# Attention's norm factor by one sum and one power on GpSimd, the third block's sum ahead of the clip, and the output projection ahead of the second transposes

## The chip, the core and the metric

The kernel runs on one core of one Trainium2 chip. The number that counts is the device time of one execution in microseconds (us), the median over the runs. Engines are called PE (TensorE, matrix products), DVE (VectorE), ACT (ScalarE), POOL (GpSimd) and SP (SyncE, which only issues DMAs here). Each works through its own list of instructions in order, and they wait for each other at semaphores.

## The reference

One transformer block on x of 32 x 64 tokens with 256 features: x + attention(norm(x), ctx), then x + mixture of experts(norm(x)). What the change touches lies in the attention, cut here to that:

```python
q = _fp8_linear_pertensor(ln_out, wq, wq_scale, q_in_scale).reshape(b, s, g, hpg, d)
q = _ln(q, qln_w, qln_b)          # likewise k, qx, kx; d = 128
core = _gqa(q, k, v)              # softmax(q k^T / sqrt(d)) v, 64 tokens per sequence
xout = _gqa(qx, kx, vx)           # keys and values from the context
cat = jnp.concatenate([core, xout], axis=-1)
catq = _div_clamp_fp8(cat, proj_smooth)
return jnp.einsum('bsi,oi->bso', catq, wproj) * (proj_in_scale * proj_w_scale)
def _ln(x, w, b):
    mu = jnp.mean(x, axis=-1, keepdims=True)
    var = jnp.mean(jnp.square(x - mu), axis=-1, keepdims=True)
    return (x - mu) * jax.lax.rsqrt(var + EPS) * w + b
```

16 query heads and 8 key heads of 128 features stand for each of the two attentions. The mean over a head is taken out of the weights ahead of the loop, so what is left of `_ln` at run time is a sum of squares, a factor `rstd` and a product.

## The kernel before, in words

The launch has three stretches: a first block that loads and splits the weights (to about 82 us), the attention (82 to 748 us), and the experts (to the end). The change lies in the attention, but for two small DVE instructions in the first block, in `context_scale_end`, where the constant of the norm is prepared.

The attention works on units N = 4 i + r: i is one of 16 tiles of 128 tokens, and r = 0 to 3 a quarter of the heads (r = 0, 1: self-attention; r = 2, 3: attention to the context). A unit has four projections of 512 columns, c = 0 (keys), 1 and 2 (queries), 3 (values). Units are pipelined over slots: in slot N each engine runs through a fixed list of steps, each on the unit N + `ahead`. The lists, written out by hand, are the arguments of `run_slots` at the end of the block, and a loop over i = 1 to 14 runs four slots a round; the slots of i = 0 and 15 are unrolled and hold the filling and the draining of the pipeline. Here a slot is called by its r: slot 1 is the one with r = 1 in the loop. The unit that is projected is three ahead, so in slots 1 and 2 it is one of self-attention (all four projections have 4 matmuls) and in slots 3 and 0 one of the context (c = 0 and 3 have 6).

How one unit passes through the engines, with the names of the steps:

- PE `pe_project(c)` (line 547) into one of two banks `b_pj`; ACT `act_raw(c)` squares it into `sq` (line 615) and copies it to `raw` (line 617), for the values only a copy.
- DVE `dve_squares(c)` (line 663) sums the squares of each head into `ssq`; POOL `pool_rstd(0)` for the keys and `pool_rstd(1)` for both blocks of queries makes `rstd` in four instructions (lines 751, 755, 758, 762); DVE `dve_norm(c)` (line 674) multiplies `raw` by it into `nrm`.
- PE `pe_transpose(c)` (line 563) into the one bank `b_tr`; ACT `act_tev(c)` (line 633) evicts it as `kT` or `qT`. `pe_transpose(1)` and `(2)` wait, beside their `nrm`, for the eviction of the one before.
- PE `pe_scores` (line 573); DVE `dve_max` (line 683, `mx`), `dve_sub` (line 690); ACT `act_exp`; DVE `dve_sum`, `dve_recip`, `dve_prob`; PE `pe_probT`, ACT `act_ptev`, PE `pe_values` (line 592).
- DVE `dve_cat` (line 712), `dve_clip` (line 721), `dve_round` (line 727) make `catq`; PE `pe_out` (line 602) adds the output projection of the unit into `b_acc`; with the last quarter of a tile DVE runs `dve_residual` (line 734) and `dve_stats`, which falls into slot 1.
- ACT also runs `act_weight_squares` (line 648), 30 times a square of an expert's weight piece over 1024 columns, which serves the experts later. It stands in slots 1 and 3 for i up to 14, behind `act_tev(2)` and ahead of `act_raw(2)`.

The order on PE in a slot is: scores, transposes 0, projections 0 and 1, transposes 1, `pe_probT`, `pe_values`, transposes 2, projection 2, `pe_out`, projection 3. On ACT: `act_tev(0)`, `act_exp`, `act_raw(0)`, `act_raw(1)`, `act_tev(1)`, `act_ptev`, `act_tev(2)`, `act_weight_squares`, `act_raw(2)`, `act_raw(3)`. On DVE the order is that of the removed line in the diff below.

Of the kernel before, what the change touches and what calls it, by code (L numbers as in the profile page):

```python
# [5 lines left out]
F32 = mybir.dt.float32  # L6
# [11 lines left out]
P = 128  # L18
# [46 lines left out]
def build(nc, x, ctxT, cols, w_all, wprojT,  # L65
# [4 lines left out]
    with ExitStack() as top:  # L70
        def sb(name, shape, dt, stack=top):
            return stack.enter_context(nc.sbuf_tensor(name, shape, dt))
# [31 lines left out]
        def rstd3(pool, n, tiles):  # L104
# [16 lines left out]
        wproj = sb("wproj", [P, KP, H], F16, attn)  # L121
        unit = sb("unit", [P, 5], F32, attn)
        unit2 = sb("unit2", [P, 5], F32, attn)
        rsm = sb("rsm", [P, KP], F32, attn)
        cout = sb("cout", [P, 1], F32, attn)

# [3 lines left out]
                 "small_done st_done t_done ssum_done stot_done sstep sinv_done wsq4_done csum_done ctot_done wscale_done n2_done tr_done ctx_step "  # L130
                 "ctxh_done xh_done lnt_done raw_done proj_done norm_done tev_done sub_done sc_done pn_done "
                 "ptev_done pt_done cev_done pv_done catq_done x1_done po_done ssq_done sq_done exp_done rs_done "
                 "mx_done sum_done rc_done clip_done pool_var pool_ve pool_pw ve3 rs3 rw_in zero_set xbuf_zero "
                 "iota_done a_done ones_set before_set mv3_done n3_done xT_done t3_done router_done both_done "
                 "rank_done xl_done gap_done egap_done route_step st3_done xn_done xnh_done scattered wl_done "
                 "wsc_step wsc_done wh_done al_done x2_done us_done sg_done ah_done ys_done "
# [21 lines left out]
        with ExitStack() as ph:  # L158
# [93 lines left out]
            def _(dve):  # L252
# [86 lines left out]
                def context_scale_end():  # L339
                    dve.wait_ge(s["ctot_done"], 1)  # L340
                    dve.tensor_scalar(half2[:, :], b_sum[:, 4:6], 0.5, TINY * TINY, ALU.mult, ALU.max).then_inc(s["ctx_step"], 1)
                    dve.wait_ge(s["ctx_step"], 1)
                    dve.tensor_scalar(shift2[:, :].bitcast(U32), half2[:, :].bitcast(U32), 1, None, ALU.logical_shift_right)\
                        .then_inc(s["ctx_step"], 1)
                    dve.wait_ge(s["ctx_step"], 2)
                    dve.tensor_scalar(root2[:, :].bitcast(U32), shift2[:, :].bitcast(U32), EXPONENT, None, ALU.bitwise_and)\
                        .then_inc(s["ctx_step"], 1)
                    dve.wait_ge(s["ctx_step"], 3)
                    dve.tensor_scalar(npow[:, :], root2[:, :], ROOT_UP, None, ALU.mult).then_inc(s["ctx_step"], 1)
                    dve.wait_ge(s["ctx_step"], 4)  # L350
                    dve.reciprocal(ninv[:, :], npow[:, :]).then_inc(s["ctx_step"], 1)
                    dve.scalar_tensor_tensor(unit[:, 4:5], npow[:, 0:1], 1 / (CTOP * CTOP), npow[:, 1:2], ALU.mult, ALU.mult)\
                        .then_inc(s["ctx_step"], 1)
                    dve.wait_ge(s["ctx_step"], 6)
                    dve.tensor_scalar(nsc[:, :], ninv[:, :], CTOP, None, ALU.mult).then_inc(s["ctx_step"], 1)
                    dve.wait_ge(s["ctx_step"], 7)
                    for a in (8, 14):
                        dve.tensor_copy(wscale[:, :, a:a + 2], nsc[:, 0:1].unsqueeze(2).to_broadcast([P, KT, 2]))
                    dve.scalar_tensor_tensor(unit2[:, :], unit[:, :], 1 / D, unit[:, :], ALU.mult, ALU.mult)\
                        .then_inc(s["wscale_done"], 1)  # L360

                statistics(0)
                statistics(1)
# [109 lines left out]
        with ExitStack() as ph:  # L473
# [1 line left out]
            sq = sb("sq", [P, 2, BANK], F32, ph)  # L475
            ssq = sb("ssq", [P, 2, NN, HC], F32, ph)
            var = sb("var", [P, 2, NN, HC], F32, ph)
            vareps = sb("vareps", [P, 2, NN, HC], F32, ph)
            root = sb("root", [P, 2, NN, HC], F32, ph)
            rstd = sb("rstd", [P, 2, NN, HC], F32, ph)  # L480
            nrm = sb("nrm", [P, NN, BANK], F32, ph)
            kT = sb("kT", [P, 2, GU, P], F32, ph)
# [124 lines left out]
            def act_raw(c):  # L607
                def step(act, i, r):
                    N = 4 * i + r
                    act.wait_ge(s["proj_done"], 4 * N + c + 1)  # L610
                    bk = b_pj[c % 2][:, :]
                    if c < NN:
                        m = NN * N + c
                        after(act, "ssq_done", m - 1)
                        act.activation(sq[:, (r * NN + c) % 2, :], bk, ACT.Square).then_inc(s["sq_done"], 1)  # L615
                        after(act, "norm_done", m - 2 * NN + 1)
                        act.activation(raw[:, r % 2, c, :], bk, ACT.Copy).then_inc(s["raw_done"], 1)  # L617
                    else:
                        after(act, "pv_done", N - 3)
                        dst = flat(v[:, r, :, :])  # L620
                        j = JV if r < 2 else 4
                        act.activation(dst, bk, ACT.Copy, scale=unit[:, j:j + 1]).then_inc(s["raw_done"], 1)
                return step
# [119 lines left out]
            def pool_rstd(q):  # L743
                def step(pool, i, r):
# [4 lines left out]
                    shape = [P, (NN - 1) if q else 1, HC]  # L749
                    pool.wait_ge(s["ssq_done"], NN * N + (NN if q else 1))  # L750
                    pool.tensor_tensor(var[:, r % 2, c, :], ssq[:, r % 2, c, :],  # L751
                                       unit2[:, j:j + 1].unsqueeze(2).to_broadcast(shape), ALU.mult)\
                        .then_inc(s["pool_var"], 1)
                    pool.wait_ge(s["pool_var"], e)
                    pool.tensor_tensor(vareps[:, r % 2, c, :], var[:, r % 2, c, :],
                                       epsc[:, 0:1].unsqueeze(2).to_broadcast(shape), ALU.add).then_inc(s["pool_ve"], 1)
                    pool.wait_ge(s["pool_ve"], e)
                    pool.tensor_tensor(root[:, r % 2, c, :], vareps[:, r % 2, c, :],  # L758
                                       neghalf[:, 0:1].unsqueeze(2).to_broadcast(shape), ALU.pow).then_inc(s["pool_pw"], 1)
                    pool.wait_ge(s["pool_pw"], e)  # L760
                    after(pool, "norm_done", NN * (N - 2) + (NN if q else 1))
                    pool.tensor_tensor(rstd[:, r % 2, c, :], root[:, r % 2, c, :],  # L762
                                       unit[:, j:j + 1].unsqueeze(2).to_broadcast(shape), ALU.mult)\
                        .then_inc(s["rs_done"], 1)
                return step

            @block.tensor
            def _(pe):
                run_slots(pe, [(1, pe_scores), (2, pe_transpose(0)), (3, pe_project(0)), (3, pe_project(1)), (2, pe_transpose(1)), (0, pe_probT), (-1, pe_values), (2, pe_transpose(2)), (3, pe_project(2)), (-2, pe_out), (3, pe_project(3))])

            @block.scalar
            def _(act):
# [2 lines left out]
            @block.vector  # L775
            def _(dve):
                def early():
                    dve.wait_ge(s["st3_done"], EARLY)
                    moments(dve, range(EARLY))

                run_slots(dve, [(1, dve_max), (1, dve_sub), (2, dve_norm(1)), (2, dve_norm(2)), (3, dve_squares(0)), (3, dve_squares(1)), (1, dve_sum), (1, dve_recip), (1, dve_prob), (-1, dve_cat), (-1, dve_clip), (-1, dve_round), (3, dve_squares(2)), (3, dve_norm(0)), (-2, dve_residual), (-2, dve_stats)], early)
                dve.wait_ge(s["st3_done"], NT)

            @block.gpsimd
# [814 lines left out]
```

## Time and profile before

| | |
|---|---|
| median of 3 runs (lowest, highest) | 1147.91 us (1146.26, 1147.92) |
| profiled execution, its own time | 1147.35 us |
| its span in the trace | 1145.6 us |
| mean granted PE clock | 0.943 of 2.4 GHz |
| busy share of the span: PE, DVE, ACT, POOL | 87%, 73%, 62%, 37% |
| attention | 82 to 748 us |

The profiled execution took 1147.35 us: its span of 1145.6 us and 1.75 us around it. A busy PE is not PE at its peak, as matmuls are pipelined.

### The profile page before, as it was taken

What the parts mean: (1) busy time and instruction counts of PE and PEld (TensorE: products, weight loads), DVE (VectorE), ACT (ScalarE), POOL (GpSimd) and SP (SyncE); (2) the same over time, 40 slices, a digit from 0 to 9 for tenths busy, and PEclk for the clock granted to TensorE, in tenths of its full rate; (3) what the DMA queues carried; (4) which work ended last, traced back from release to release, by engine and by line L of the source; (5) the groups of instructions that cost most, each with busy time, mean ns of one, the idle gap of its engine ahead of it and who ended that gap; (6) DMA issues with size and microseconds to landing.
All of it is one profiled execution on the core that took longest, in us unless ns stands there. A gap on an engine that the chain in (4) does not pass through costs nothing. (4 is left out here: it accounts for less than half of the span.)

```text
span 1145.6 us, 23540 instructions
## 1 busy us (share of the span) xinstructions
PE 993.2 (87%) x7206; PEld 695.2 (61%) x7207; DVE 834.8 (73%) x1592; ACT 716.0 (62%) x1223; POOL 420.9 (37%) x657
## 2 busy tenths in 40 slices
PE   1557999999999999999999999858999789999980
PEld 1444666766666766766666677654556446666650
DVE  6566888898888898888888889878766633444434
ACT  5967777777777777777777777454554444445540
POOL 3104444444444444444444444200877101222120
PEclk8559999999999999999999999968999989999995
DMA  9244110100101000010000100032444141000006
GB/s 279 46 93 166 38 38 19 37 18 18 37 18 37 18 21 34 18 37 18 28 27 18 37 18 18 1 129 93 140 145 153 61 138 61 28 27 23 27 27 229
DMA packets 31201, 69.34 MB, mean 61 GB/s; under 512 B 5216, under 2 KB 15200, under 8 KB 30784
## 3 DMA queue, kind: packets, MB, share of 16 engines
q1 hardware_dynamic: 23712, 52.25, 13.8%
q0 software_dynamic: 6304, 14.57, 4.8%
q10 hardware_dynamic: 1152, 2.10, 0.5%
q8 instruction: 18, 0.29, 0.1%
q14 instruction: 15, 0.12, 0.0%
HBM read 57.60 MB, written 16.55 MB: 65 GB/s over the span
## 5 line engine op out<-in xcount | busy, mean ns | idle before, releaser
L758 POOL TENSOR_TENSOR root<-vareps,neghalf 128x4 f32<-128x4 f32 (+1 forms) x128 | 169.0, 1321 | 10.0
L751 POOL TENSOR_TENSOR var<-ssq,unit 128x4 f32<-128x4 f32 (+1 forms) x128 | 50.1, 391 | 315.5 <-DVE ssq L663 315.5
L547 PE MATMUL b_pj<-w_hi,xq 128*128 128x512 f16 x384 | 147.1, 383 | 6.3 <-PEq L158 6.3
L563 PE MATMUL b_tr<-ident,nrm 128*128 128x128 f32 x768 | 120.3, 279 | 35.9 <-ACT qT L633 17.4
L547 PE MATMUL b_pj<-w_lo,xq 128*128 128x512 f16 x384 | 147.1, 383 | 0.0
L663 DVE TENSOR_REDUCE ssq<-sq 128x4 f32<-128x512 f32 x192 | 128.5, 682 | 15.6 <-ACT sq L615 15.5
L674 DVE TENSOR_TENSOR nrm<-raw,rstd 128x512 f32<-128x512 f32 x192 | 126.4, 686 | 16.2 <-POOL rstd L762 14.5
L573 PEld LDWEIGHTS b_sc<-kT,qT 128*128 128x128 f32 x1024 | 124.3, 192 | 9.3 <-ACT qT L633 0.3
L563 PEld LDWEIGHTS b_tr<-ident,nrm 128*128 128x128 f32 x768 | 85.3, 145 | 73.3 <-DVE nrm L674 42.4
L573 PE MATMUL b_sc<-kT,qT 128*128 128x64 f32 x1024 | 121.3, 272 | 0.0
L615 ACT ACTIVATE sq<-b_pj 128x512 f32<-128x512 f32 x192 | 113.1, 589 | 10.0 <-PE b_pj L547 9.5
L633 ACT ACTIVATE qT<-b_tr,col 128x512 f32<-128x512 f32 x128 | 100.9, 788 | 23.5 <-PE b_tr L563 23.4
L617 ACT ACTIVATE raw<-b_pj 128x512 f32<-128x512 f32 x192 | 114.5, 597 | 0.0
L633 ACT ACTIVATE kT<-b_tr,col 128x512 f32<-128x512 f32 x64 | 49.7, 777 | 94.1 <-PE b_tr L563 94.1
L1330 POOL DMA_INDIRECT ybuf<-xg,goes x39 | 37.4, 959 | 190.0 <-ACT xg L1431 190.0
L1484 DVE SCALAR_TENSOR_TENSOR ea<-b_eu,uu,esg 128x512 f32<-128x512 f32 x39 | 29.3, 751 | 87.7 <-ACT esg L1416 87.7
L712 DVE TENSOR_TENSOR cat<-b_o,rsm 128x512 bf16<-128x512 f32 x128 | 82.0, 682 | 2.0 <-PE b_o L592 1.9
L683 DVE TENSOR_REDUCE mx<-b_sc 128x8 f32<-128x512 f32 x64 | 44.0, 688 | 44.9 <-PE b_sc L573 44.9
L592 PE MATMUL b_o<-probT,v 64*128 64x128 f32 x1024 | 75.1, 286 | 0.6 <-ACT probT L655 0.6
L1416 ACT ACTIVATE esg<-b_eg,ug 128x512 f32<-128x512 f32 x39 | 26.8, 687 | 73.5 <-PE b_eu L1351 73.5
L592 PEld LDWEIGHTS b_o<-probT,v 64*128 64x128 f32 x1024 | 62.8, 189 | 11.5 <-issue 9.2
L602 PE MATMUL b_acc<-wproj,catq 128*128 128x256 f16 x512 | 67.2, 275 | 1.3 <-DVE catq L727 1.3
(262 smaller groups left out, 2313.6 us busy)
## 6 DMA issues: line engine op xcount, KB each, us to landing
nst<-in_ffw SPq DMA_DIRECT2D x30, 512.0 KB, 3.3
wload<-in_ffw SPq DMA_DIRECT2D x30, 512.0 KB, 3.4
xbuf<-zero SPq DMA_DIRECT2D x39, 128.0 KB, 1.7
xg<-xbuf SPq DMA_DIRECT2D x9, 512.0 KB, 3.9
back<-ybuf SPq DMA_DIRECT2D x8, 512.0 KB, 7.0
w<-in_w_all POOLq DMA_DIRECT2D x12, 256.0 KB, 9.2
x_sb<-in_x SPq DMA_DIRECT2D x4, 512.0 KB, 6.8
cstage<-in_ctxT SPq DMA_DIRECT2D x1, 2048.0 KB, 9.5
```

The source lines that it names most:

```text
L547: last = pe.matmul(o, a[:, k, bass.ts(i, P)], w[:, k, at:at + BANK], start=(k == 0 and n_ == 0), stop=(k == KT - 1 and n_ == len(terms) - 1))
L563: last = pe.transpose(o, nrm[:, c, hd * P:(hd + 1) * P], ident[:, :])
L573: last = pe.matmul(b_sc[:, (g * 2 + b) * S:(g * 2 + b + 1) * S], qT[:, r % 2, g * 2 + b, :], kT[:, r % 2, g, b * S:(b + 1) * S], start=Tru ...
L592: last = pe.matmul(b_o[b][:, g * P:(g + 1) * P], v[b * S:(b + 1) * S, r, g, :], probT[b * S:(b + 1) * S, r % 2, g, :], start=True, stop=True)
L602: last = pe.matmul(b_acc[:, 0:H], catq[:, r % 2, hd, :], wproj[:, r * n + hd, :], start=(r == 0 and hd == 0), stop=(r == 3 and hd == n - 1))
L615: act.activation(sq[:, (r * NN + c) % 2, :], bk, ACT.Square).then_inc(s["sq_done"], 1)
L617: act.activation(raw[:, r % 2, c, :], bk, ACT.Copy).then_inc(s["raw_done"], 1)
L633: act.activation(flat(dst), b_tr[:, :], ACT.Identity, scale=col[:, at:at + 1], bias=col[:, at + 1:at + 2]).then_inc(s["tev_done"], 1)
L663: dve.tensor_reduce(ssq[:, r % 2, c, :], sq[:, (r * NN + c) % 2, :].rearrange("p (a b) -> p a b", b=D), axis=AX.X, op=ALU.add).then_inc(s[ ...
L674: dve.tensor_tensor(nrm[:, c, :].rearrange("p (a b) -> p a b", b=D), raw[:, r % 2, c, :].rearrange("p (a b) -> p a b", b=D), wide(rstd[:, ...
L712: last = dve.tensor_tensor(cat16[:, :, b * S:(b + 1) * S], b_o[b][:, :].rearrange("p (a b) -> p a b", b=S), wide(rsm[:, r * n:(r + 1) * n] ...
L758: pool.tensor_tensor(root[:, r % 2, c, :], vareps[:, r % 2, c, :], neghalf[:, 0:1].unsqueeze(2).to_broadcast(shape), ALU.pow).then_inc(s[" ...
```

## The change

Three edits. The factor `rstd` on POOL is made by two instructions instead of four: ACT's squares carry a scale of 1/sqrt(128), so that DVE's sum is a mean, POOL adds eps over the square of the unit and takes the power -1/2. The constant `epsu` for that is made once in the first block. In DVE's list the step `dve_squares(2)` goes from behind `dve_round` to ahead of `dve_clip`. In PE's list `pe_out` goes from between projections 2 and 3 to between projection 1 and transposes 1.

```diff
--- before.py
+++ after.py
@@ -121,6 +121,7 @@
         wproj = sb("wproj", [P, KP, H], F16, attn)
         unit = sb("unit", [P, 5], F32, attn)
         unit2 = sb("unit2", [P, 5], F32, attn)
+        epsu = sb("epsu", [P, 5], F32, attn)
         rsm = sb("rsm", [P, KP], F32, attn)
         cout = sb("cout", [P, 1], F32, attn)
 
@@ -130,7 +131,7 @@
                  "small_done st_done t_done ssum_done stot_done sstep sinv_done wsq4_done csum_done ctot_done wscale_done n2_done tr_done ctx_step "
                  "ctxh_done xh_done lnt_done raw_done proj_done norm_done tev_done sub_done sc_done pn_done "
                  "ptev_done pt_done cev_done pv_done catq_done x1_done po_done ssq_done sq_done exp_done rs_done "
-                 "mx_done sum_done rc_done clip_done pool_var pool_ve pool_pw ve3 rs3 rw_in zero_set xbuf_zero "
+                 "mx_done sum_done rc_done clip_done pool_var epsu_done ve3 rs3 rw_in zero_set xbuf_zero "
                  "iota_done a_done ones_set before_set mv3_done n3_done xT_done t3_done router_done both_done "
                  "rank_done xl_done gap_done egap_done route_step st3_done xn_done xnh_done scattered wl_done "
                  "wsc_step wsc_done wh_done al_done x2_done us_done sg_done ah_done ys_done "
@@ -356,8 +357,10 @@
                     dve.wait_ge(s["ctx_step"], 7)
                     for a in (8, 14):
                         dve.tensor_copy(wscale[:, :, a:a + 2], nsc[:, 0:1].unsqueeze(2).to_broadcast([P, KT, 2]))
-                    dve.scalar_tensor_tensor(unit2[:, :], unit[:, :], 1 / D, unit[:, :], ALU.mult, ALU.mult)\
+                    dve.scalar_tensor_tensor(unit2[:, :], unit[:, :], 1 / EPS, unit[:, :], ALU.mult, ALU.mult)\
                         .then_inc(s["wscale_done"], 1)
+                    dve.wait_ge(s["wscale_done"], 2)
+                    dve.reciprocal(epsu[:, :], unit2[:, :]).then_inc(s["epsu_done"], 1)
 
                 statistics(0)
                 statistics(1)
@@ -475,8 +478,6 @@
             sq = sb("sq", [P, 2, BANK], F32, ph)
             ssq = sb("ssq", [P, 2, NN, HC], F32, ph)
             var = sb("var", [P, 2, NN, HC], F32, ph)
-            vareps = sb("vareps", [P, 2, NN, HC], F32, ph)
-            root = sb("root", [P, 2, NN, HC], F32, ph)
             rstd = sb("rstd", [P, 2, NN, HC], F32, ph)
             nrm = sb("nrm", [P, NN, BANK], F32, ph)
             kT = sb("kT", [P, 2, GU, P], F32, ph)
@@ -612,7 +613,7 @@
                     if c < NN:
                         m = NN * N + c
                         after(act, "ssq_done", m - 1)
-                        act.activation(sq[:, (r * NN + c) % 2, :], bk, ACT.Square).then_inc(s["sq_done"], 1)
+                        act.activation(sq[:, (r * NN + c) % 2, :], bk, ACT.Square, scale=SCALE).then_inc(s["sq_done"], 1)
                         after(act, "norm_done", m - 2 * NN + 1)
                         act.activation(raw[:, r % 2, c, :], bk, ACT.Copy).then_inc(s["raw_done"], 1)
                     else:
@@ -749,24 +750,16 @@
                     shape = [P, (NN - 1) if q else 1, HC]
                     pool.wait_ge(s["ssq_done"], NN * N + (NN if q else 1))
                     pool.tensor_tensor(var[:, r % 2, c, :], ssq[:, r % 2, c, :],
-                                       unit2[:, j:j + 1].unsqueeze(2).to_broadcast(shape), ALU.mult)\
-                        .then_inc(s["pool_var"], 1)
+                                       epsu[:, j:j + 1].unsqueeze(2).to_broadcast(shape), ALU.add).then_inc(s["pool_var"], 1)
                     pool.wait_ge(s["pool_var"], e)
-                    pool.tensor_tensor(vareps[:, r % 2, c, :], var[:, r % 2, c, :],
-                                       epsc[:, 0:1].unsqueeze(2).to_broadcast(shape), ALU.add).then_inc(s["pool_ve"], 1)
-                    pool.wait_ge(s["pool_ve"], e)
-                    pool.tensor_tensor(root[:, r % 2, c, :], vareps[:, r % 2, c, :],
-                                       neghalf[:, 0:1].unsqueeze(2).to_broadcast(shape), ALU.pow).then_inc(s["pool_pw"], 1)
-                    pool.wait_ge(s["pool_pw"], e)
                     after(pool, "norm_done", NN * (N - 2) + (NN if q else 1))
-                    pool.tensor_tensor(rstd[:, r % 2, c, :], root[:, r % 2, c, :],
-                                       unit[:, j:j + 1].unsqueeze(2).to_broadcast(shape), ALU.mult)\
-                        .then_inc(s["rs_done"], 1)
+                    pool.tensor_tensor(rstd[:, r % 2, c, :], var[:, r % 2, c, :],
+                                       neghalf[:, 0:1].unsqueeze(2).to_broadcast(shape), ALU.pow).then_inc(s["rs_done"], 1)
                 return step
 
             @block.tensor
             def _(pe):
-                run_slots(pe, [(1, pe_scores), (2, pe_transpose(0)), (3, pe_project(0)), (3, pe_project(1)), (2, pe_transpose(1)), (0, pe_probT), (-1, pe_values), (2, pe_transpose(2)), (3, pe_project(2)), (-2, pe_out), (3, pe_project(3))])
+                run_slots(pe, [(1, pe_scores), (2, pe_transpose(0)), (3, pe_project(0)), (3, pe_project(1)), (-2, pe_out), (2, pe_transpose(1)), (0, pe_probT), (-1, pe_values), (2, pe_transpose(2)), (3, pe_project(2)), (3, pe_project(3))])
 
             @block.scalar
             def _(act):
@@ -778,7 +771,7 @@
                     dve.wait_ge(s["st3_done"], EARLY)
                     moments(dve, range(EARLY))
 
-                run_slots(dve, [(1, dve_max), (1, dve_sub), (2, dve_norm(1)), (2, dve_norm(2)), (3, dve_squares(0)), (3, dve_squares(1)), (1, dve_sum), (1, dve_recip), (1, dve_prob), (-1, dve_cat), (-1, dve_clip), (-1, dve_round), (3, dve_squares(2)), (3, dve_norm(0)), (-2, dve_residual), (-2, dve_stats)], early)
+                run_slots(dve, [(1, dve_max), (1, dve_sub), (2, dve_norm(1)), (2, dve_norm(2)), (3, dve_squares(0)), (3, dve_squares(1)), (1, dve_sum), (1, dve_recip), (1, dve_prob), (-1, dve_cat), (3, dve_squares(2)), (-1, dve_clip), (-1, dve_round), (3, dve_norm(0)), (-2, dve_residual), (-2, dve_stats)], early)
                 dve.wait_ge(s["st3_done"], NT)
 
             @block.gpsimd
```

## Rows read from the trace of the kernel before

**Rows 1.** Waits of the loop, 156.9 to 726 us: us in total, times, longest.

```profile
PEld b_tr L563 <- DVE nrm L674: 34.8, 50, 1.3
...
DVE nrm L674 <- POOL rstd L762: 10.4, 28, 0.4
```

**Rows 2.** Timeline of DVE, one slot 1 and the next slot's start: start, us.

```profile
400.93 0.69 DVE L683 TENSOR_REDUCE mx<-b_sc 128x8 f32<-128x512 f32 x1 [1.05 <-PE b_sc L573]
...
406.75 1.28 DVE L712 TENSOR_TENSOR cat<-b_o,rsm 128x512 bf16<-128x512 f32 x2
408.15 0.43 DVE L721 TENSOR_SCALAR catq<-cat 128x1024 f16<-128x1024 bf16 x1
...
408.96 0.68 DVE L663 TENSOR_REDUCE ssq<-sq 128x4 f32<-128x512 f32 x1
409.55 0.68 DVE L674 TENSOR_TENSOR nrm<-raw,rstd 128x512 f32<-128x512 f32 x1
...
411.12 0.67 DVE L683 TENSOR_REDUCE mx<-b_sc 128x8 f32<-128x512 f32 x1
```

**Rows 3.** Timeline of DVE, the first slot 1 behind the loop.

```profile
726.00 0.69 DVE L683 TENSOR_REDUCE mx<-b_sc 128x8 f32<-128x512 f32 x1 [1.14 <-PE b_sc L573]
...
727.34 1.30 DVE L674 TENSOR_TENSOR nrm<-raw,rstd 128x512 f32<-128x512 f32 x2
```

**Rows 4.** Timeline of ACT, the end of slots 1 and 2.

```profile
407.20 1.04 ACT L648 ACTIVATE nst<-nst 128x1024 f32<-128x1024 f32 x1
...
408.24 0.58 ACT L615 ACTIVATE sq<-b_pj 128x512 f32<-128x512 f32 x1
...
417.55 0.60 ACT L615 ACTIVATE sq<-b_pj 128x512 f32<-128x512 f32 x1 [0.16 <-PE b_pj L547]
```

**Rows 5.** Timeline of PE, the slot 0 ahead of that, and its start.

```profile
715.53 0.61 PE L563 MATMUL b_tr<-ident,nrm 128*128 128x128 f32 x4
...
718.13 0.60 PE L563 MATMUL b_tr<-ident,nrm 128*128 128x128 f32 x4
...
720.57 0.63 PE L563 MATMUL b_tr<-ident,nrm 128*128 128x128 f32 x4 [0.31 <-ACT qT L633]
...
721.90 1.04 PE L602 MATMUL b_acc<-wproj,catq 128*128 128x256 f16 x8
722.78 0.38 PE L547 MATMUL b_pj<-w_hi,ctxh 128*128 128x512 f16 x1
...
724.07 1.89 PE L573 MATMUL b_sc<-kT,qT 128*128 128x64 f32 x16
...
728.08 0.66 PE L563 MATMUL b_tr<-ident,nrm 128*128 128x128 f32 x4 [1.67 <-DVE nrm L674]
```

**Rows 6.** Timeline of POOL, the queries' factor between slots 1 and 2.

```profile
409.71 0.58 POOL L751 TENSOR_TENSOR var<-ssq,unit 128x8 f32<-128x8 f32 x1 [2.82 <-DVE ssq L663]
...
410.65 1.63 POOL L758 TENSOR_TENSOR root<-vareps,neghalf 128x8 f32<-128x8 f32 x1
```

**Rows 7.** Timeline of DVE in the first block.

```profile
36.38 0.69 DVE L327 TENSOR_SCALAR xq<-y 128x2048 f16<-128x2048 bf16 x1 [0.79 <-ACT y L452]
```

**Rows 8.** Timeline of PE: transposes 2 of slots 1 and 2.

```profile
405.86 0.63 PE L563 MATMUL b_tr<-ident,nrm 128*128 128x128 f32 x4 [0.42 <-ACT qT L633]
...
415.94 0.63 PE L563 MATMUL b_tr<-ident,nrm 128*128 128x128 f32 x4 [0.15 <-ACT qT L633]
```

**Rows 9.** Timeline of PE in the draining of the pipeline.

```profile
738.86 1.74 PE L592 MATMUL b_o<-probT,v 64*128 64x128 f32 x16 [0.63 <-ACT probT L655]
740.53 1.89 PE L602 MATMUL b_acc<-wproj,catq 128*128 128x256 f16 x8
742.35 1.30 PE L592 MATMUL b_o<-probT,v 64*128 64x128 f32 x16
```

**Rows 10.** Timeline of DVE in the draining.

```profile
739.21 0.43 DVE L727 TENSOR_SCALAR catq<-catq 128x1024 uint16<-128x1024 uint16 x1
```

**Rows 11.** Busy time by stretch, draining: stretch, length, PE, PEld, DVE, ACT, POOL, PE clock, DMA.

```profile
741.00:742.00 1.00, 1.00 (x6) 0.70 (x5) 0.97 (x3) 0.00 (x0) 0.00 (x0) 0.50 0.00 0
```

## The prediction

> **What bounds the kernel now.** I read the page's busy shares first, then the list of waits for the attention's loop, then the timelines of the four engines through one round of four slots, since the three edits only reorder or shorten work inside these slots. No engine there is saturated. What repeats is a ring: PE's scores let DVE's `mx` start, `mx` and `dve_sub` let ACT go through its exponentials and four evictions to `act_tev(1)`, that eviction lets PE start transposes 2, and behind them PE has projections and the next scores. The waits that the edits aim at stand in the list [rows 1]: PE's transposes 1 for DVE's `nrm` (34.8 us over the loop) and `nrm` for POOL's `rstd` (10.4 us, 28 times). The yardstick is the round: `mx` of a slot 1 starts at 400.93 us [rows 2] and of the slot 1 eight rounds later at 726.00 [rows 3], so a round takes 325.07 / 8 = 40.63 us.
>
> The place that decides is the end of a slot on DVE and ACT. In slot 1 ACT has the weight square of 1.04 us ahead of `sq` for the third projection, which starts at 408.24; in slot 2, without it, `sq` only waits for PE [rows 4]. DVE finishes `cat` at 406.75 + 1.28 = 408.03 and spends that time on clip and round, so its third sum starts at 408.96 without a wait [rows 2]. Today clip and round cover ACT's weight square.
>
> **The change part by part.** *Third sum ahead of the clip.* In slots 1 and 3 DVE now reaches the sum at about 408.03 and stands still until `sq` is through. From the start of `sq` to the sum lie at least its own 0.58 us [rows 4] and at most the 0.72 us between the two rows (408.96 - 408.24); I take 0.63, its length and a handover. Behind the waiting sum are queued clip, round, `dve_norm(0)`, in slot 1 also residual and statistics, and the next slot's `mx`. The sum itself takes 0.59 of the queue (408.96 to 409.55), clip and round 0.81 (408.15 to 408.96) [rows 2]. So `dve_norm(0)` starts 0.63 + 0.59 + 0.81 = 2.03 us after `sq` starts, where it was 1.31 (409.55 - 408.24). Who waits: PE's transposes 0 of the next slot, 0.74 behind a norm (728.08 - 727.34) [rows 3, 5], and in slot 2 `mx`.
>
> *Output projection ahead of transposes 1.* It costs 0.88 us of PE (722.78 - 721.90) [rows 5] and moves these into the gap in which PE waited for `nrm`, so the stretch from transposes 2 to the scores gets shorter by as much. That is a gain of up to 0.88 us in each slot in which PE's return sets `mx`. Its operand is ready, as `catq` is rounded in the slot before.
>
> *Two POOL instructions instead of four.* The chain from the third sum to `rstd` loses a sum and a product. The first instruction takes 0.58 and the power 1.63 [rows 6], which stay. Their saving shows only where `nrm` waited for `rstd`, and the new ring doesn't pass there: transposes 1 come 0.88 us later on PE, behind the output projection. I set it to nothing. The cover is that projection; without it the 10.4 us of [rows 1] would be the most it could give. ACT's scale is an argument of the same instruction. The reciprocal and its wait in the first block stand ahead of an instruction that waits 0.79 us for ACT [rows 7]: nothing, and a short instruction if that cover were gone.
>
> *The new round*, followed from `mx` of slot 1 along what comes last:
>
> Slot 1: `sq` starts 7.31 us after `mx` (408.24 - 400.93) if transposes 2 are no later than now. PE reaches them, counted from `mx`, at -1.93 + 1.89 + 2.17 + 0.88 + 2.13 = 5.14 at most (terms below; 1.89 is the scores' own length, an upper end [rows 5]), where they now start at 4.93 [rows 2, 8]. I take them as unchanged and keep 0.2 for the range. Then 2.03 to the norm and 1.57 from norm to the next `mx` with residual and statistics (411.12 - 409.55): 10.91, where it was 10.19.
>
> Slot 2: `mx` to transposes 2 is 4.82 (415.94 - 411.12) [rows 2, 8], set by ACT as now; to `sq` 1.61 (417.55 - 415.94), to the norm 2.03: 8.46 from `mx` to norm. PE's stretch without the output projection no longer ends last here; this is where its 0.88 us is earned.
>
> Slot 3: norm to transposes 0 0.74, to transposes 1 2.60 (718.13 - 715.53, six and four matmuls) and 0.88 for the projection now ahead of them, to transposes 2 2.44 less the wait of 0.31 = 2.13 [rows 5]; transposes 2 to `sq` with the weight square 2.38 (408.24 - 405.86), to the norm 2.03: 10.76.
>
> Slot 0: 0.74 + 2.60 + 0.88 + 2.13 = 6.35 to transposes 2, then 3.50 less 0.88 = 2.62 to the scores (724.07 - 720.57) and 1.93 to `mx` (726.00 - 724.07) [rows 3, 5]: 10.90.
>
> With plain projections the 2.60 is 2.17, as two of ten matmuls fall away. The sum is 10.91 + 8.46 + 10.76 + 10.90 = 41.03 us for a round, 0.40 more than 40.63. Over the 14 rounds of the loop that is +5.6 us. I set the filling of the pipeline to nothing: the shorter POOL chain helps in its first slots and the two weight squares of i = 0 take it back, 1 us either way.
>
> *The draining.* In the last slots there is nothing for `pe_out` to hide behind, and it now stands ahead of `pe_probT` and `pe_values`. PE has to wait for `catq` of one unit before it may start the values of the next: what were two chains side by side becomes one. Now the values of the last but one unit start at 738.86 and of the last at 742.35 [rows 9]. After the change the first can start only behind the round that ends at 739.21 + 0.43 = 739.64 [rows 10], a handover of 0.1, the output projection (0.88, or 1.82 as in 742.35 - 740.53) and the transposes of the probabilities (half of what 2.13 leaves beside 1.30 for the values, rounded up to 0.5): 741.1 to 742.1. To the last values it is values 1.1 (2.13 less twice 0.5) to 1.74, `cat` to the end of the round 2.21 (408.96 - 406.75), two handovers and again the projection: 4.4 to 6.0. So they start at 745.5 to 748.0, 3.2 to 5.7 us later; I take 4.5, between ends that differ only in PE's clock. In these slots the granted clock has fallen to 0.50, the 1.2 of the two levels 1.2 and 2.4 GHz, by 741 us [rows 11], after PE had idled for `prob` and `cat`, and the projection took 1.89 us instead of 1.04 [rows 5, 9].
>
> The Trainium skill ("TensorE: Matmul & The Clock Gate", Part 1) says that the lower clock is the default and that activity releases it. The trace agrees (0.50 at 741 us); taken alone the rule would put the draining at its upper end, 5.7 instead of 4.5.
>
> *Sum:* 1147.35 + 5.6 + 4.5 = 1157.5 us by the profiled execution, which lies 0.56 below the median of 1147.91. In terms of the median 1158.0 us.
>
> **The rivals.** *The weight square is covered after all (faster).* If `sq` were ready in slots 1 and 3 as in slot 2, 1.61 instead of 2.38 us behind transposes 2, each of the two slots would lose 0.77 and the round would be 39.49: 14 x -1.14 = -16.0, with the draining 1147.91 - 16.0 + 4.5 = 1136.4 us. For it speaks that PE's idle ahead of transposes 1 really is filled. Against it speaks ACT's order: the square and then `sq` follow each other without a gap (407.20 + 1.04 = 408.24) [rows 4], and nothing in the change moves them. It decides as soon as the odd slots' two stalls together come out 0.7 us under my terms.
>
> *It nets out.* With handovers 0.1 us shorter at the three sums and the two transposes 0 that the ring passes, the round is 40.53 (-1.4 over the loop), and with the draining at its lower end of 3.2 the time is 1147.91 + 1.8 = 1149.7 us. For it speaks that 0.63 and 0.74 are handovers read from single places; against it, that the draining alone is then still the larger term.
>
> *POOL and DVE block each other (much slower).* The new sum and power on POOL start beside clip, round and norm. If POOL's pair held DVE's norm back to its end, the norm would start 0.75 (409.71 - 408.96) + 0.58 + 1.63 = 2.96 us behind the third sum's start instead of 1.40, 1.56 later in each slot of the ring: 4 x 1.56 x 14 = 87 us, 1245 us. Against it: POOL's first instruction ran from 409.71 to 410.29 and so ended with DVE's norm (409.55 + 0.68 = 410.23) [rows 2, 6], which shows POOL yielding. The Trainium skill ("SBUF — State Buffer", Who interferes with whom) has DVE and GpSimd share a port pair that whoever is first holds for a whole instruction. By that rule 1245 us is possible if the power comes first; the rows show only the other order.
>
> **How the numbers follow.** My forecast has a chance of 0.80, the faster rival 0.10, the netting out 0.07, blocking 0.03. About 0.2% (1145.6 to 1150.2) is what a measurement tells from no change. For the forecast alone the round may be 40.7 to 41.8 (handovers shorter by half of that; or 0.2 us later, as for transposes 2 of slot 1, in each of the four slots), +1 to +17 us with the middle at 5.6, the draining 3.2 to 5.7, the filling 1 either way. Both ends at once are unlikely; the range is 1149 to 1168 us. Faster 0.11, same 0.07, slower 0.82.
>
> **What would show it.** In the profile after: in slots 1 and 3 DVE's `ssq` waits for ACT's `sq` for 0.8 to 1.6 us, in slots 2 and 0 hardly; transposes 0 on PE wait for `nrm` (about 1 us in slot 2); transposes 1 no longer do; `nrm` no longer waits for POOL; `mx` to `mx` in slot 1 is near 10.9, in slot 2 near 9.0, and the round near 41.0. In the draining the output projections wait for `catq` and the last one ends some 4.5 us later against the last loop round. I am wrong if `ssq` does not wait in the odd slots, if a DVE instruction gets longer beside POOL's power, or if PE's stretch from transposes 0 to transposes 2 differs from 5.6 us in slots 3 and 0.

## The result and the profile after

| | before | after |
|---|---|---|
| median of 6 runs (lowest, highest), us | 1146.91 (1145.68, 1147.92) | 1159.06 (1158.60, 1161.60) |
| ratio, 95% interval | | 1.011 (1.0097 to 1.0123) |
| profiled execution; its span, us | 1147.35; 1145.6 | 1158.03; 1156.3 |
| mean granted PE clock | 0.943 | 0.947 |

The changed kernel is 1.1% slower; 1158.0 was forecast. The attention's steps stand one line lower in the changed file (the sums are L664 for L663), POOL's add and power in L752 and L756. The list of waits through the loop, 156.9 to 731 us (us in total, times, longest), answers to [rows 1]:

```profile
DVE ssq L664 <- ACT sq L616: 62.4, 125, 1.5
...
PEld b_tr L564 <- DVE nrm L675: 33.3, 42, 1.2
```

What POOL's edit aimed at is gone: no row of DVE's `nrm` waiting for POOL's `rstd` is left. The output projection has filled PE's gap ahead of transposes 1; the 42 waits for `nrm` that stay are transposes 0 of three of the four slots in 14 rounds, as PE's timeline shows. In their place DVE's sums wait 62.4 us for ACT's `sq`; in the list of the kernel before that was:

```profile
DVE ssq L663 <- ACT sq L615: 5.5, 28, 0.3
```

DVE's timeline through one round (start, us; in brackets the idle time ahead) answers to [rows 2, 3]:

```profile
402.84 0.69 DVE L684 TENSOR_REDUCE mx<-b_sc 128x8 f32<-128x512 f32 x1 [0.24 <-PE b_sc L574]
...
408.66 1.28 DVE L713 TENSOR_TENSOR cat<-b_o,rsm 128x512 bf16<-128x512 f32 x2
410.84 0.69 DVE L664 TENSOR_REDUCE ssq<-sq 128x4 f32<-128x512 f32 x1 [0.90 <-ACT sq L616]
411.44 0.42 DVE L722 TENSOR_SCALAR catq<-cat 128x1024 f16<-128x1024 bf16 x1
411.89 0.43 DVE L728 TENSOR_SCALAR catq<-catq 128x1024 uint16<-128x1024 uint16 x1
412.24 0.69 DVE L675 TENSOR_TENSOR nrm<-raw,rstd 128x512 f32<-128x512 f32 x1
...
413.81 0.67 DVE L684 TENSOR_REDUCE mx<-b_sc 128x8 f32<-128x512 f32 x1
...
420.87 0.69 DVE L664 TENSOR_REDUCE ssq<-sq 128x4 f32<-128x512 f32 x1
...
422.88 0.68 DVE L684 TENSOR_REDUCE mx<-b_sc 128x8 f32<-128x512 f32 x1
...
431.62 0.69 DVE L664 TENSOR_REDUCE ssq<-sq 128x4 f32<-128x512 f32 x1 [1.49 <-ACT sq L616]
...
433.63 0.68 DVE L684 TENSOR_REDUCE mx<-b_sc 128x8 f32<-128x512 f32 x1
...
441.61 0.69 DVE L664 TENSOR_REDUCE ssq<-sq 128x4 f32<-128x512 f32 x1 [0.72 <-ACT sq L616]
...
443.93 0.69 DVE L684 TENSOR_REDUCE mx<-b_sc 128x8 f32<-128x512 f32 x1 [0.23 <-PE b_sc L574]
```

The reader is to see the third sum right behind `cat` and what it waits: 0.90 us in slot 1, nothing in slot 2, 1.49 in slot 3 and 0.72 in slot 0. Over 14 rounds these are 14 x 3.11 = 43.5 of the 62.4 us; the rest are short waits of the first two sums. Clip, round and norm follow it, so all of them are late by that wait. From `mx` to `mx` the four slots take 10.97, 9.07, 10.75 and 10.30 us where they took 10.19, 9.82, 10.35 and 10.27: a round of 41.09 instead of 40.63 us. Why the sum waits stands in ACT's timeline, the answer to [rows 4]: the weight square of 1.04 us runs to 410.22 and `sq` starts there, while in slot 2, where there is none, `sq` waits for PE only.

```profile
409.18 1.04 ACT L649 ACTIVATE nst<-nst 128x1024 f32<-128x1024 f32 x1
...
410.22 0.58 ACT L616 ACTIVATE sq<-b_pj 128x512 f32<-128x512 f32 x1
...
420.24 0.60 ACT L616 ACTIVATE sq<-b_pj 128x512 f32<-128x512 f32 x1 [0.16 <-PE b_pj L548]
```

PE's timeline of slots 2 and 0 (answer to [rows 5, 8]) shows who waits and where the gain is. Transposes 0 start 0.74 us behind the norm (412.98 after 412.24) and PE idles 1.05 us for it; the output projection stands at 415.20, and transposes 1 follow it without a wait. In slot 0 the way from transposes 0 to transposes 2 is 5.59 us (433.76 to 439.35).

```profile
412.98 0.66 PE L564 MATMUL b_tr<-ident,nrm 128*128 128x128 f32 x4 [1.05 <-DVE nrm L675]
...
415.20 1.04 PE L603 MATMUL b_acc<-wproj,catq 128*128 128x256 f16 x8
416.07 0.60 PE L564 MATMUL b_tr<-ident,nrm 128*128 128x128 f32 x4
...
433.76 0.66 PE L564 MATMUL b_tr<-ident,nrm 128*128 128x128 f32 x4 [0.62 <-DVE nrm L675]
...
439.35 0.66 PE L564 MATMUL b_tr<-ident,nrm 128*128 128x128 f32 x4
...
442.00 1.90 PE L574 MATMUL b_sc<-kT,qT 128*128 128x64 f32 x16
```

POOL's timeline (answer to [rows 6]) has the add at 0.31 us and the power at 1.74, where the first instruction took 0.58 and the power 1.63; DVE's clip, round and norm beside them took 0.42, 0.43 and 0.69 us against 0.43, 0.43 and 0.68 [rows 2, 10]:

```profile
411.61 0.31 POOL L752 TENSOR_TENSOR var<-ssq,epsu 128x8 f32<-128x8 f32 x1 [3.83 <-DVE ssq L664]
412.07 1.74 POOL L756 TENSOR_TENSOR rstd<-var,neghalf 128x8 f32<-128x8 f32 x1 [0.16 <-POOL var L752]
```

The draining starts with the first slot 1 behind the loop, on DVE's timeline:

```profile
731.57 0.69 DVE L684 TENSOR_REDUCE mx<-b_sc 128x8 f32<-128x512 f32 x1 [0.31 <-PE b_sc L574]
```

PE's timeline from there on, the answer to [rows 9]:

```profile
745.26 1.05 PE L603 MATMUL b_acc<-wproj,catq 128*128 128x256 f16 x8 [3.58 <-DVE catq L728]
...
750.15 1.89 PE L603 MATMUL b_acc<-wproj,catq 128*128 128x256 f16 x8 [2.32 <-DVE catq L728]
751.97 1.88 PE L593 MATMUL b_o<-probT,v 64*128 64x128 f32 x16
756.17 1.20 PE L603 MATMUL b_acc<-wproj,catq 128*128 128x256 f16 x8 [2.32 <-DVE catq L728]
```

Each output projection now waits for `catq`, 3.58, 2.32 and 2.32 us. Counted from that `mx`, the last values start at 751.97 - 731.57 = 20.40 us where they started at 742.35 - 726.00 = 16.35.

**Where the 10.7 us of the two spans are** (1156.3 - 1145.6): first block to the first `ssq` 83.35 us against 84.67 (-1.3), filling to the first loop `mx` 71.74 against 72.25 (-0.5), 14 rounds 576.48 against 569.08 (+7.4), draining to the end of the last statistics of x 26.8 against 22.0 (+4.8), experts 397.9 against 397.6 (+0.3). Of the loop's 7.4 us, 6.2 are the rounds with 0.44 us each on the mean, and 1.2 fell in a single slot 2 (of the round from 360.54), which took 10.28 us (`mx` 371.51 to 381.79) instead of 9.07. The windows of one microsecond (stretch, length, PE, PEld, DVE, ACT, POOL, PE clock, DMA) show why: there, and again in the draining, the granted clock was 0.50, the 1.2 of its two levels 1.2 and 2.4 GHz.

```profile
371.00:372.00 1.00, 1.00 (x7) 0.44 (x5) 0.85 (x3) 0.55 (x1) 0.52 (x1) 0.61 0.00 0
372.00:373.00 1.00, 1.00 (x4) 0.42 (x3) 0.97 (x3) 0.28 (x2) 0.00 (x0) 0.50 0.00 0
...
751.00:752.00 1.00, 1.00 (x7) 0.46 (x5) 0.00 (x0) 0.00 (x0) 0.00 (x0) 0.50 0.00 0
```

### The profile page after: what moved, and what is told of

It is laid out like the page before. It is cut to its first block and busy times, and to the rows that moved or that the text cites. A ratio compares the mean times of both kernels' runs of the same rounds, so it can differ in the third digit from the quotient of the medians.

```text
span 1156.3 us, 23299 instructions
## 1 busy us (share of the span) xinstructions
PE 991.5 (86%) x7206; PEld 700.2 (61%) x7207; DVE 834.5 (72%) x1593; ACT 716.8 (62%) x1223; POOL 339.2 (29%) x401
## 5 line engine op out<-in xcount | busy, mean ns | idle before, releaser
L664 DVE TENSOR_REDUCE ssq<-sq 128x4 f32<-128x512 f32 x192 | 131.6, 686 | 80.2 <-ACT sq L616 76.8
L756 POOL TENSOR_TENSOR rstd<-var,neghalf 128x4 f32<-128x4 f32 (+1 forms) x128 | 176.8, 1381 | 17.5 <-POOL var L752 14.0
L752 POOL TENSOR_TENSOR var<-ssq,epsu 128x4 f32<-128x4 f32 (+1 forms) x128 | 33.8, 264 | 422.8 <-DVE ssq L664 422.8
L1409 ACT ACTIVATE esg<-b_eg,ug 128x512 f32<-128x512 f32 x39 | 26.8, 687 | 73.8 <-PE b_eu L1344 73.8
L603 PEld LDWEIGHTS b_acc<-wproj,catq 128*128 128x128 f16 x512 | 50.3, 99 | 27.7 <-DVE catq L728 8.8
```

What stands on the lines that cost most here:

```text
L603: last = pe.matmul(b_acc[:, 0:H], catq[:, r % 2, hd, :], wproj[:, r * n + hd, :], start=(r == 0 and hd == 0), stop=(r == 3 and hd == n - 1))
L664: dve.tensor_reduce(ssq[:, r % 2, c, :], sq[:, (r * NN + c) % 2, :].rearrange("p (a b) -> p a b", b=D), axis=AX.X, op=ALU.add).then_inc(s[ ...
L756: pool.tensor_tensor(rstd[:, r % 2, c, :], var[:, r % 2, c, :], neghalf[:, 0:1].unsqueeze(2).to_broadcast(shape), ALU.pow).then_inc(s["rs_ ...
```

## Experiments

The theory is that of the prediction: the weight square on ACT, no longer covered by clip and round, delays the third sum in the odd slots and costs more than the output projection gains; the draining adds its own loss. Rivals: the projection's new place is what costs; POOL's two instructions cost or gain; the sum ahead of clip is bad by itself, square or not. The engines' lists are shown with one step on a line, and `...` marks what is left out.

### Each edit of the changed kernel undone, or one alone

**The sum back** (`e1_sum_back`), all else as changed:

```diff
 (-1, dve_cat),
-(3, dve_squares(2)),
 (-1, dve_clip),
 (-1, dve_round),
+(3, dve_squares(2)),
 (3, dve_norm(0)),
```

> Only the DVE edit is undone: the third sum stands behind the round again; the two POOL instructions and PE's new place of the output projection stay. Theory (the sum's wait for ACT's weight square costs the time): clip and round cover the square again, the round of four slots is 39.5 us (slot 1 10.2, slot 2 9.0, slot 3 10.3, slot 0 9.9) against 40.65 before, 14 x -1.17 = -16.4, the draining stays 4.8 longer: 1135 us, ratio to before 0.990. First rival (the output projection ahead of transposes 1 costs the time, as it delays transposes 2): stays at 1159 us. Second rival (POOL's pair beside DVE costs the time): stays near 1159 us.

1135.38 us (1134.31 to 1136.80), ratio to before 0.9904 (0.9887 to 0.9920). DVE's timeline gives a round of 39.48 us (350.79 to 390.27), from slot 1 to slot 1:

```profile
350.79 0.69 DVE L684 TENSOR_REDUCE mx<-b_sc 128x8 f32<-128x512 f32 x1 [0.73 <-PE b_sc L574]
...
390.27 0.69 DVE L684 TENSOR_REDUCE mx<-b_sc 128x8 f32<-128x512 f32 x1 [0.73 <-PE b_sc L574]
```

Its waits from 156.9 to 690 us, nearly the whole loop, have the sums' wait for `sq` down from 62.4 to 11.1 us, and `nrm` waiting for POOL again, although POOL runs only two instructions here:

```profile
DVE nrm L675 <- POOL rstd L756: 13.1, 27, 0.7
DVE ssq L664 <- ACT sq L616: 11.1, 41, 0.5
```

One step of DVE's list decides the sign: with it where it was, the other two edits make the kernel 1% faster.

**The output projection back** (`e2_out_back`), the sum ahead of clip:

```diff
 (3, pe_project(1)),
-(-2, pe_out),
 (2, pe_transpose(1)),
...
 (3, pe_project(2)),
+(-2, pe_out),
 (3, pe_project(3)),
```

> Only the PE edit is undone: the output projection stands between projections 2 and 3 again; the third sum stays ahead of the clip. Theory: the stalls of the sum stay and nothing is earned in the slot behind, the round is 41.5 us (slot 1 10.9, slot 2 9.8), 14 x 0.83 = +11.6, the draining is as before: 1158 us, ratio 1.010, with the draining 4.8 us shorter and the loop 5 us longer than in the changed kernel. First rival: back to 1147 us.

1156.55 us (1155.93 to 1157.33), ratio 1.0082 (1.0065 to 1.0099). The round is 41.35 us, so the projection's new place gains 0.26 a round beside the moved sum, and its loss in the draining (26.8 us in the trace of the changed kernel against 22.6 here) is larger than these 14 x 0.26 = 3.6 us. DVE's timeline, from slot 1 to slot 1:

```profile
403.57 0.69 DVE L684 TENSOR_REDUCE mx<-b_sc 128x8 f32<-128x512 f32 x1 [1.10 <-PE b_sc L574]
...
444.92 0.69 DVE L684 TENSOR_REDUCE mx<-b_sc 128x8 f32<-128x512 f32 x1 [1.11 <-PE b_sc L574]
```

**The POOL edit alone** (`e3_pool_only`): both lists as in the kernel before (the two diffs above together).

> Only the POOL edit is left: one sum and one power, both lists in the order of before. Theory: the norm's waits for POOL vanish (10.4 us of waiting in the loop), but transposes 2 are set by ACT's eviction of transposes 1, so the round stays at 40.6 us and only the filling is 0.5 to 1 us shorter: 1146 us, ratio 0.999 to 1.000. Rival (the chain to the factor bounds the loop): 1137 us. Second rival (POOL's pair blocks DVE): above 1150 us.

1145.19 us (1143.49 to 1145.51), ratio 0.9980 (0.9970 to 0.9989). The round is 40.62 us against 40.63 before, though `nrm` no longer waits for POOL; in the traces the first block is 1.0 and the filling 1.4 us shorter. With these four kernels the two list edits can be set against each other, by rounds:

| round, us | sum behind round | sum ahead of clip |
|---|---|---|
| projection between projections 2 and 3 | 40.62 | 41.35 |
| projection ahead of transposes 1 | 39.48 | 41.09 |

The projection is worth 1.14 us a round, but only 0.26 once the sum stands ahead; the sum costs 0.73, and 1.61 once the projection has been moved.

### The suspected cause taken away

**The weight square last** (`e4_square_last`): the changed kernel, with ACT's square behind all it delays.

```diff
 (2, act_tev(2)),
-(0, act_weight_squares),
 (3, act_raw(2)),
 (3, act_raw(3)),
+(0, act_weight_squares),
```

> The changed kernel with ACT's weight square moved behind the last copy of the slot; all three edits stay. Theory: the third sum finds its squares ready in slots 1 and 3 as it does in slot 2, the round is 39.5 us, -15.8 over the loop, +4.8 in the draining: 1135 us, ratio 0.990, and the waits of the sum for ACT fall from some 60 us in the loop to under 20. First and second rival: the square has nothing to do with it, 1159 us.

1136.61 us (1135.56 to 1137.73), ratio 0.9913 (0.9897 to 0.9930); round 39.56 us (351.22 to 390.78). The sum is still ahead of clip and only the square has moved: the wait of 0.90 us in slot 1 is gone and the 1.49 of slot 3 are 0.72, so it is the square and not the sum's place in itself. The size of the wait was missed: it stays at 32.6 us where under 20 was expected, but no single one is longer than 0.7 us, and at that length the slots come within 0.08 us a round of `e1_sum_back`. The row of the waits from 156.9 to 695 us:

```profile
DVE ssq L664 <- ACT sq L616: 32.6, 96, 0.7
```

And the round on DVE's timeline:

```profile
351.22 0.69 DVE L684 TENSOR_REDUCE mx<-b_sc 128x8 f32<-128x512 f32 x1 [0.23 <-PE b_sc L574]
...
390.78 0.69 DVE L684 TENSOR_REDUCE mx<-b_sc 128x8 f32<-128x512 f32 x1 [0.24 <-PE b_sc L574]
```

### The draining by itself

**The changed kernel with PE's old order in the last four slots** (`e6_drain_only`). `run_slots` takes a second list for N of 62 and above; its projections, which these slots don't have, are left out of it.

```diff
-                def slot(i, r):
+                def slot(i, r, steps=steps):
...
-                    slot(N // 4, N % 4)
+                    slot(N // 4, N % 4, drain if drain is not None and N >= at else steps)
...
+drain=[(1, pe_scores), (2, pe_transpose(0)), (2, pe_transpose(1)), (0, pe_probT),
+       (-1, pe_values), (2, pe_transpose(2)), (-2, pe_out)], at=4 * NT - 2
```

> The changed kernel, only the last four slots have PE's order of before. Theory: the loop stays at 41.1 us a round and the draining gives its 4.8 us back: 1154 us, ratio 1.0065. Rival: 1159 us.

1153.29 us (1152.72 to 1153.50), ratio 1.0051 (1.0035 to 1.0068). The loop's round stays 41.09 us and the draining falls from 26.8 to 21.0 us, that is by 5.8; the medians also differ by 1159.06 - 1153.29 = 5.8.

**The same on top of the sum put back** (`e5_sum_back_drain`).

> The two POOL instructions and the output projection ahead of transposes 1, the third sum behind the round as before, and in the last four slots PE's order of before (output projection behind the values). Theory: the loop of the run with the sum put back (39.5 us a round) and the draining of before (21.5 us from the last slot 1 to the end of the attention, instead of 26.3): 1130.5 us, ratio 0.9855, faster than both kernels. Rival (the longer draining is only the other side of a shorter loop): stays at 1135 us.

1127.91 us (1127.01 to 1128.65), ratio 0.9829 (0.9813 to 0.9846): the fastest of all kernels here, 1.7% under the kernel before. It gained 7.5 us over `e1_sum_back` by the medians where 4.8 was expected; the two traces' drainings are 28.2 and 22.1 us long, a difference of 6.1, and where the medians have the rest no trace shows. On PE the last values again start without waiting for an output projection's `catq` in between (timeline):

```profile
722.98 1.68 PE L593 MATMUL b_o<-probT,v 64*128 64x128 f32 x16
724.59 1.05 PE L603 MATMUL b_acc<-wproj,catq 128*128 128x256 f16 x8
726.98 1.05 PE L603 MATMUL b_acc<-wproj,catq 128*128 128x256 f16 x8 [1.34 <-DVE catq L728]
```

**And on top of the square put last** (`e7_square_last_drain`), the sum ahead of clip.

> All three edits, ACT's weight square behind the last copy, and PE's order of before in the last four slots. Theory: 39.55 us a round and the short draining: 1132 us, ratio 0.987; so the third sum's place is worth nothing either way once the square is out of its way. Rival (the sum ahead of the clip is a gain of its own): 1127 us or less.

1129.93 us (1128.74 to 1130.86), ratio 0.9852 (0.9836 to 0.9869), round 39.56. It does not beat `e5_sum_back_drain`, from which it differs in the places of the sum and of the square: it is 2.0 us slower by the medians and 0.07 us a round. With the square out of the way the sum ahead of clip costs little, but no gain is seen from it either.

### What POOL's edit is worth

**Four POOL instructions, sum behind round, projection moved, old draining** (`e8_four_pool_drain`): the kernel before with the projection's move and the draining list, so `e5_sum_back_drain` without its POOL edit.

> The kernel before with the output projection ahead of transposes 1 and PE's old order in the last four slots: four POOL instructions, the sum behind the round. The forecast's view of POOL (worth nothing in the new ring): 1132 us, 0.5 to 1 us of filling above the first run of this call. Second view, from the rows after: with PE's gap filled the norm is late for transposes 1 in slot 1 when POOL needs four instructions (norm 2.4 us behind mx instead of 1.4), which moves transposes 2 and DVE's list by 0.4 to 0.5 us a round: 1138 us, with waits of nrm for POOL back in the list, 0.4 to 1.3 us in each slot.

1136.81 us (1136.04 to 1137.29), ratio 0.9911 (0.9894 to 0.9927), round 40.04 us. The second view of the expectation came close and the first (1132) did not hold. So the POOL edit is worth 1136.81 - 1127.91 = 8.9 us there, of which 14 x 0.56 = 7.8 are the rounds. The waits from 156.9 to 690 us have what POOL's longer chain makes of `nrm`:

```profile
DVE nrm L674 <- POOL rstd L762: 43.4, 53, 1.2
```

and the timelines have one of them, in a slot 1 of 10.73 us with its `mx` at 394.19; POOL's first instruction for it starts 0.75 us ahead of that `mx`:

```profile
393.44 0.58 POOL L751 TENSOR_TENSOR var<-ssq,unit 128x8 f32<-128x8 f32 x1 [2.83 <-DVE ssq L663]
...
396.59 1.29 DVE L674 TENSOR_TENSOR nrm<-raw,rstd 128x512 f32<-128x512 f32 x2 [0.90 <-POOL rstd L762]
```

**The changed kernel with four POOL instructions** (`e9_four_pool`): both lists as changed.

> The changed kernel without its POOL edit: third sum ahead of the clip, output projection ahead of transposes 1, four POOL instructions as before. The forecast's term (POOL's saving is worth nothing in the changed kernel but in the filling): the norm may start 0.2 to 0.6 us later, inside the sum's wait for ACT, so the round stays at 41.1 us and the time is 1160 us, ratio 1.011, 0.5 to 1.5 us above the changed kernel. Rival (the two instructions are worth some 9 us, as between the two runs with the sum put back): 1168 us, ratio 1.018.

1160.02 us (1159.61 to 1160.38), ratio 1.0110 (1.0093 to 1.0127), round 41.10 us. The same edit is worth nothing that can be measured here. `nrm` does wait for POOL again, and the sums wait less for `sq` than in the changed kernel (44.3 instead of 62.4 us, 57 times instead of 125): DVE comes to the first two sums later and finds their `sq` done. The third sum's own waits hardly change, 0.89, 0, 1.37 and 0.67 us in slots 1, 2, 3 and 0. The rows of its list of waits from 156.9 to 731 us:

```profile
DVE ssq L663 <- ACT sq L615: 44.3, 57, 1.4
...
DVE nrm L674 <- POOL rstd L762: 22.3, 41, 0.7
```

POOL's timeline has its first instruction in a slot 1 with `mx` at 403.55, so 1.56 us ahead of it:

```profile
401.99 0.31 POOL L751 TENSOR_TENSOR var<-ssq,unit 128x8 f32<-128x8 f32 x1 [2.57 <-DVE ssq L663]
```

## Why the forecast came out as it did

The main mechanism was right: the time and the sign came from the two places that the prediction named, and the runs took both away separately. That the spans came so near (10.7 us where 10.1 were forecast) is partly luck: the loop took 1.8 us more than its term, and the first block and the filling, set to nothing, gave 1.8 back. Point by point:

- *The stall and what is queued behind it.* From `sq` to `dve_norm(0)` 2.03 us were forecast, 2.02 came (410.22 to 412.24); from norm to transposes 0 0.74 and 0.74. The waits of 0.90 and 1.49 us in the odd slots lie within the 0.8 to 1.6. `e4_square_last` shows the cause.
- *The round.* Slot by slot as the prediction divided it: `mx` to `mx` in slot 1 10.97 (forecast 10.91); `mx` to norm in slot 2 8.45 (8.46); norm to norm in slot 3 10.76 (10.76); norm to `mx` in slot 0 10.91 (10.90). The sum is 41.09 (41.03). The 0.06 is slot 1, where transposes 2 "as unchanged" start 4.97 us behind `mx` instead of 4.93 and `sq` 7.38 instead of 7.31.
- *The output projection.* Transposes 0 to 2 took 5.58 and 5.59 us in slots 3 and 0, 5.61 were forecast. The gain is in slot 2, as said (9.07 instead of 9.82).
- *Loop.* +7.4 us where +5.6 were forecast: +0.6 from the size of the rounds and 1.2 from the one slot with the fallen clock, a term that the sum did not have.
- *Waits "in slots 2 and 0 hardly"*: missed for slot 0; the sum waits 0.72 us there, on `sq` of a projection that PE ends late. It costs nothing in the round, since the next `mx` behind it waits another 0.23 us for PE's scores.
- *The draining.* The last values came 4.05 us later (4.5 taken): of the two output projections on the way the first took 1.05 us, the second 1.89 at the granted clock of 0.50. Behind them another 0.7 followed, as the values ran 1.88 us instead of 1.30 [rows 9] at the granted clock of 0.50. Together 4.8, and 5.8 by `e6_drain_only`.
- *POOL's edit at nothing.* Right for this change (`e9_four_pool`) and, but for some 2 us outside the loop, for the old lists (`e3_pool_only`). The cover named for it was wrong: the prediction had the moved projection hide POOL's chain, which would have held with the sum put back too. `e8_four_pool_drain` has that projection, and four POOL instructions cost 8.9 us. In the changed kernel two other things stand against the longer chain. The sum ahead of clip starts POOL 1.56 us ahead of `mx` in slot 1 instead of 0.75, earlier by the 0.81 of clip and round (with the sum put back even two instructions leave `nrm` 13.1 us of waits, in `e1_sum_back`); so `nrm` starts 1.82 us behind `mx` in `e9_four_pool` and 2.40 in `e8_four_pool_drain`, and in the former PE's transposes 1 follow the output projection without a wait. What DVE still loses, 0.32 to 0.67 us in three of the four slots, goes into its sums' waits for `sq`. How much of the cover is the sum's place and how much the stall, no run separates.
- *Filling and first block.* Set to nothing; -0.5 and -1.3 came. That the first block's is the edit's is not shown: without any edit there `e8_four_pool_drain` has its first `ssq` at 83.11 and `e9_four_pool` at 84.47, where the kernel before had it at 84.67. The reciprocal ran inside the wait for ACT, of which 0.56 of 0.79 us [rows 7] was left.
- *Rivals.* The faster one, with the square covered, gave a round of 39.49 us and 1136.4: `e1_sum_back` and `e4_square_last`, which cover the square again or move it, took 39.48 and 39.56 us and 1135.38 and 1136.61. Its arithmetic was sound and its condition absent, for nothing moved the square. *Netting out*: the handovers were not shorter. *Blocking* did not happen: the norm started at 412.24, 0.17 us behind POOL's power, and took 0.69 us against 0.68 [rows 2]. The Trainium skill ("SBUF — State Buffer", Who interferes with whom) has the shared port pair held exclusively; by that the norm would have waited for the power's end at 413.81. In this order, power first, the rows show it did not; the measurement decides.

By medians the difference is 1159.06 - 1146.91 = 12.2 us where 10.1 were forecast. The profiled execution was the fastest one of the changed kernel, at 1158.03; what the other runs had more, up to 1161.60, no trace shows.

## What to carry to other kernels

Before a step is moved up an in-order queue, look at what its input waits for on the other engine, and at what the steps that it overtakes were covering: here 0.8 us of clip and round hid a 1.04 us square, and taking them away cost more than the whole gain of the other edit. An edit's worth depends on the others: the same two POOL instructions were worth nothing in the changed kernel and 8.9 us with the sum behind the round, so undo edits one at a time before a bundle is judged. An order tuned for the loop can be wrong for its draining; a list of its own for the last four slots gave back 5.8 us and more.

## What the runs showed of the hardware that was not expected

The granted clock fell to 0.50 within the loop, which in the trace of the kernel before ran at the full clock. In the changed kernel it was one slot 2 (windows above), where the plain projections took 0.63 us each instead of 0.38; PE had idled 1.05 us for `nrm`, as it does in every slot 2, and a piece of 512 KB had landed between 369.0 and 370.8 us. In `e9_four_pool` a slot 2 also took 10.28 us, and the windows around it (columns as above) show the same fall, with PE idle 0.78 of 2 us and a transfer just ahead:

```profile
454.00:456.00 2.00, 1.22 (x6) 0.78 (x7) 1.85 (x5) 0.41 (x1) 1.92 (x2) 0.82 0.37 147
456.00:458.00 2.00, 2.00 (x6) 0.76 (x5) 1.97 (x4) 1.31 (x3) 0.42 (x2) 0.50 0.00 0
```

That idle time and a transfer came together does not account for it. One round later, in the changed kernel's slot 2 with the transposes 0 at 412.98, a piece landed at the same place, PE was busy for the same 0.95 of 2 us, and the granted clock stayed at 1.00:

```profile
369.00:371.00 2.00, 0.95 (x9) 0.81 (x9) 1.97 (x5) 0.58 (x1) 1.53 (x2) 1.00 0.75 262
371.00:373.00 2.00, 2.00 (x9) 0.85 (x7) 1.82 (x5) 0.83 (x2) 0.52 (x1) 0.56 0.00 0
...
411.00:413.00 2.00, 0.95 (x10) 0.81 (x9) 1.97 (x5) 0.87 (x2) 1.24 (x2) 1.00 0.80 260
413.00:415.00 2.00, 2.00 (x12) 1.16 (x13) 1.82 (x4) 0.78 (x1) 0.81 (x1) 1.00 0.01 2
```

What else has to come together stays open.
